# A vision tower on one core: the causal mask moves from TensorE to VectorE, and the rank inputs are computed with features in rows

## The chip, the cores and the metric

The kernel runs on one core of one Trainium2 chip. The metric is the device time of one execution in microseconds (us), the median of several executions. A core has TensorE (PE in the rows, with its weight loads as PEld), VectorE (DVE), ScalarE (ACT), GpSimd (POOL) and SyncE (SP), each with its own instruction stream. Streams wait for one another on semaphores only. PSUM, which TensorE writes, has eight banks.

## The reference, cut to what matters

The input is 128 images of 3x224x224. Each becomes 196 patch tokens through a first product, a layer norm, an exact GELU and a second product; a class token stands in front, so an image has 197 tokens of 192 features.

```
h = h + attn(layernorm(h))     # 12 heads of 16, causal mask, softmax, out projection
h = h + ffn(layernorm(h))      # despite its name a second attention, without a mask
# ffn: probs = softmax(xf @ Wg.T + bg) over 8 experts; the best two keep their weight (combine)
#      hA = xf @ A.T + ba                              (8 experts x rank 16 = 128 "rank inputs")
#      delta = 2 * ((hA * combine per expert) @ Bm + combine @ bb)
#      qkv = xf @ Wqkv.T + bqkv + delta, then attention and out projection
```

Everything is fp32 in the reference. The kernel computes scores from three bf16 parts of each query and key.

## The kernel before, in words

Two images make a pair; 64 pairs go through the kernel. An image is two row tiles, `a = 0` with 99 tokens and `a = 1` with 98. The two attentions are `s = 0` (causal) and `s = 1`. For each pair and attention there are twelve units of four heads: `u = 0..11`, of image `b = u // 6`, row tile `a = u // 3 % 2` and head group `u % 3`.

**Pass 1** (`pass1`, L706) computes the scores of a unit, queries in rows, into one of two PSUM slots `z` of two banks each. `maximum` (L1210) on VectorE takes each row's maximum with one reduction for the four heads. For `s = 0`, units with `a = 0` need 99 keys and units with `a = 1` need 197. Before its four matmuls such a unit issues `causal` (L697): two bf16 matmuls, identity times a mask of -1e9, that fill the diagonal block, on which the scores are then accumulated. `max_cut` (L1217) splits the twelve maxima of a row in three bf16 parts, `turn_max` (L726) transposes them, and `copy_mT` sends them into three rows of the queries. **Pass 2** (`pass2`, L737) computes the scores again, keys in rows, with the maximum already subtracted, ScalarE takes the exponential (`exps`), GpSimd zeroes what is masked (`zero`), and `av` multiplies with the values.

**Routing.** After the second layer norm `gate` (L648) computes, tokens in rows, 136 columns per tile: 128 rank inputs and 8 logits. `copy_gate` (ScalarE) brings them to SBUF (`gs`), `choose1` to `choose3` (VectorE) make the experts' weights `comb` and multiply them into the rank inputs (`hw`, L1286). `turn_hw` (L659) transposes `hw` and `comb` in eight transposes, `copy_hwT` (ScalarE) brings both to SBUF, and `qk2` and `v2` use them.

**Order.** Each engine has its own `body(i)`, written out by hand as one list, which runs as a loop over the pairs from i = 2 to 60 and is unrolled outside it. One pass through the bodies works on pairs `i - 1` to `i + 3` at once. TensorE's instructions run in the order of its list, each behind the semaphores that it names: a late result holds all that is listed behind its reader. A unit of pass 1 waits until the unit that last used its slot has been reduced. Pass 1 of attention 0 (pair `i + 2`) stands at the end of the body, mixed with `qk2_start` and `qk2` (pair `i + 1`) and the last steps of attention 1 (pair `i`); the next body begins with `patch`, `av` and `pass2` of attention 0, the second of which waits for the twelfth maximum. SP's list issues the transfers of the query and key parts (`stack`), of sums and heads (`pack_sums`, `pack_heads`) and the stores; GpSimd's issues the image loads (`load_x`) and cuts the parts (`cut_mid`, `cut_lo`).

Of the kernel before, what the change touches and what calls it, by code (L numbers as in the profile page):

```python
# [24 lines left out]
BF16 = mybir.dt.bfloat16  # L25
# [79 lines left out]
def vit_tower(nc, x, w1, b1, w2, lnp, wqkv1, wo1, wgl, wqkv2, wlora, wo2, ident, identb, masks, marks, rank8, out):  # L105
    with ExitStack() as ctx:
# [6 lines left out]
        def cnt2(name, per):  # L113
# [18 lines left out]
        mask_s = sb("mask_s", [HALF + 1, 2, HALF + 1], BF16)  # L132
# [13 lines left out]
        hw = sb("hw", [HALF + 1, 4, ER])  # L146
# [29 lines left out]
        gs = sb("gs", [HALF + 1, 4, ER + EXPERTS])  # L176
# [56 lines left out]
        gate_mm = cnt("gate_mm", 2)  # L233
        gate_copied = cnt("gate_copied", 2)
# [6 lines left out]
        hwT_copied = cnt("hwT_copied", 2)  # L241
# [11 lines left out]
                     (wgl_s[:, :, :], wgl), (rank_s[:, :], rank8), (wlora_s[:, :], wlora), (wo_s[1][:, :, :], wo2)]  # L253
# [17 lines left out]
        def _(sp):  # L271
# [59 lines left out]
            def body(i):  # L331
# [4 lines left out]
                if live(i0):  # L336
                    stack(1, i0, 1, 1)
                    stack(1, i0, 2, 0)
                    stack(1, i0, 1, 2)
                    stack(1, i0, 2, 1)  # L340
                    stack(1, i0, 2, 2)
                if live(i_1):
                    pack_heads(1, i_1)
                    pack_sums(1, i_1)
                    save_inverse(1, i_1)
                    spread_sums(1, i_1)
# [7 lines left out]
                if live(i2):  # L354
                    stack(0, i2, 0, 0)
                    stack(0, i2, 1, 0)
                    stack(0, i2, 0, 1)
                    stack(0, i2, 1, 1)
                    stack(0, i2, 0, 2)
                    stack(0, i2, 1, 2)  # L360
                    stack(0, i2, 2, 0)
                    stack(0, i2, 2, 1)
                    stack(0, i2, 2, 2)
# [30 lines left out]
        def _(pool):  # L394
# [64 lines left out]
            def body(i):  # L459
# [5 lines left out]
                if live(i0):  # L465
                    cut_lo(1, i0, 2)
                if live(i1):
# [3 lines left out]
                    zero(i1, 1, 1)  # L471
                if live(i2):
                    rsqrt(0, i2, 0)
                if live(i1):
                    zero(i1, 2, 0)
                    zero(i1, 2, 1)
# [4 lines left out]
                if live(i3):  # L481
                    load_x(i3, 0, 1)
# [16 lines left out]
                if live(i3):  # L499
                    load_x(i3, 1, 1)  # L500
                if live(i0):
                    keep(1, i0)
                if live(i3):
                    load_x(i3, 0, 2)
                if live(i1):
                    divide(0, i1)
                if live(i2):
                    cut_mid(0, i2, 0)
                    cut_lo(0, i2, 0)
                    cut_mid(0, i2, 1)  # L510
                    cut_lo(0, i2, 1)
                if live(i1):
# [3 lines left out]
                if live(i3):  # L516
                    load_x(i3, 0, 3)
                if live(i1):
                    rsqrt(2, i1, 1)
                if live(i3):  # L520
                    load_x(i3, 1, 2)
# [3 lines left out]
                if live(i1):  # L525
                    cut_mid(1, i1, 0)
                    cut_lo(1, i1, 0)
                    cut_mid(1, i1, 1)
                    cut_lo(1, i1, 1)
                if live(i3):  # L530
                    load_x(i3, 1, 3)
                if live(i1):
                    cut_mid(1, i1, 2)
# [21 lines left out]
        def _(pe):  # L555
# [92 lines left out]
            def gate(n, b, *held):  # L648

                pe.wait_ge(n2T_copied.sem, n2T_copied.at(n, b + 1))  # L650
                released(pe, held)
                for a in range(2):
                    cols = image_cols(b, a * TR, (a + 1) * TR)
                    dst = ps[0:TR, 6 + b, 256 * a:256 * a + ER + EXPERTS]
                    pe.matmul(dst, nT2[0:FC, 0, cols], wgl_s[0:FC, 0, :], start=True, stop=False)
                    mm = pe.matmul(dst, nT2[0:FC + 1, 1, cols], wgl_s[0:FC + 1, 1, :], start=False, stop=True)
                mm.then_inc(gate_mm.sem, 1)

            def turn_hw(n, *held):  # L659

                pe.wait_ge(hw_done.sem, hw_done.at(n, 1))
                released(pe, held)
                for t in range(4):
                    pe.transpose(ps[0:ER, 4, t * TR:(t + 1) * TR], hw[:, t, :], id_s[0:TR, 0:TR])
                    mm = pe.transpose(ps[0:1 + EXPERTS, 5, t * TR:(t + 1) * TR], comb[:, t, :], id_s[0:TR, 0:TR])
# [10 lines left out]
            def qk2(n, m):  # L676

                if m == 0:
                    pe.wait_ge(hwT_copied.sem, hwT_copied.at(n, 2))
# [5 lines left out]
            def v2(n, b, *held):  # L685
                pe.wait_ge(hwT_copied.sem, hwT_copied.at(n, 2))
# [9 lines left out]

            def causal(z, a, which):  # L697

                r = ROWS[a]
                for k in range(2):  # L700
                    dst = ps[0:r, 2 * z + k, 0:2 * TOK].rearrange("p (h c) -> p h c", h=2)
                    pe.matmul(dst[:, :, a * ROWS[0]:a * ROWS[0] + r], idb_s[0:r, 0:r],  # L702
                              mask_s[0:r, which, 0:r].unsqueeze(1).to_broadcast([r, 2, r]), start=True, stop=False,
                              skip_group_check=True)

            def pass1(s, n, u, z, *held):  # L706
# [9 lines left out]
                if s == 0:  # L716
                    causal(z, a, a)
                for h in range(GH):
# [3 lines left out]
                                   Ks[s][0:SR, hd, image_cols(b, 0, keys)], start=(s == 1), stop=True,  # L722
                                   skip_group_check=(s == 0))
# [51 lines left out]
            def body(i):  # L775
# [7 lines left out]
                if live(i_1):  # L783
                    av(1, i_1, 5, ((mT_copied[0], i1, 1), (hwT_copied, i0, 2), (av_copied[1], i_1, 4),))
# [6 lines left out]
                if live(i1):  # L791
                    pass2(0, i1, 1, 0, 0, ((exp_done[0], i1, 1),))
# [706 lines left out]
```

## Time and profile before

| what | value |
|---|---|
| median of 3 runs | 4671.45 us (4667.93 to 4684.93) |
| the profiled execution, its span | 4658.95 us, 4657.3 us |
| mean granted clock of TensorE | 0.979 |
| PE busy, share of the span | 95% |
| DVE, ACT, POOL busy | 66%, 51%, 40% |
| DMA | 444.65 MB, 95 GB/s |

The share of a busy engine is a mean over the whole span. A repeated body shows itself as the same instruction at a fixed distance in time. Two figures are taken from a timeline: the duration of one record, and the distance from the start of one record to the start of the next, which for pipelined instructions is shorter than the duration and is what a stream of them costs. A fp32 matmul leaves two records, a transpose or a bf16 matmul one.

### The profile page before, as it was taken

Reading aid. Unit: us, or ns where it says so; the run is one execution under the profiler, and the core shown is the slowest. Engines: PE = TensorE matmul, PEld = TensorE weight load, DVE = VectorE, ACT = ScalarE, POOL = GpSimd, SP = SyncE. Lnnn points to the kernel's source line nnn. Section 1 sums busy time; section 2 is a strip of 40 time slices with the busy share of each in tenths; the row PEclk is TensorE's granted clock in tenths of the full one; section 3 lists DMA queues with packets and bytes.
Section 4 is the critical chain, followed back from the end, with each engine's and each line's share of the span. In section 5 each row is a group of like instructions: output and inputs, shape, how many; then the busy total and the mean of one; then the engine's idle time right before and its main releaser. Section 6 shows DMA issues by size and latency. Waiting matters only on the chain.

```text
span 4657.3 us, 126372 instructions
## 1 busy us (share of the span) xinstructions
PE 4409.7 (95%) x40576; PEld 3577.2 (77%) x40576; DVE 3072.0 (66%) x7502; ACT 2391.4 (51%) x4414; POOL 1881.4 (40%) x3092
## 2 busy tenths in 40 slices
PE   4899999999999999999999999999999999999996
PEld 3677777877877877877777877877787877877874
DVE  3566666767666667667667766666667667666753
ACT  1454555555554555555555555555555555555552
POOL 3343433434433433434433433433444434433431
PEclk7899999999999999999999999999999999999997
DMA  3455555555555555555555555555555555555542
GB/s 65 84 94 98 97 98 97 102 98 99 102 96 94 101 100 98 102 98 99 95 99 97 102 100 95 100 99 93 100 101 95 102 101 96 101 100 97 101 81 43
DMA packets 512581, 444.65 MB, mean 95 GB/s; under 512 B 117695, under 2 KB 487495, under 8 KB 512528
## 3 DMA queue, kind: packets, MB, share of 16 engines
q1 hardware_dynamic: 468816, 337.76, 42.0%
q0 software_dynamic: 32768, 101.88, 11.3%
q10 hardware_dynamic: 10944, 4.33, 0.7%
q8 instruction: 31, 0.51, 0.1%
q14 instruction: 22, 0.18, 0.0%
HBM read 143.28 MB, written 21.80 MB: 35 GB/s over the span
## 4 chain that ended last, share of the span: by engine, by line
PE 78%; DVE 8%; issue 5%; ACT 3%; POOL 2%; SPq 1%; DMA 1%; ACTq 0%; POOLq 0%; DVEq 0%
PE ps L568 11%; PE ps L769 11%; PE ps L721 9%; PE ps L748 9%; PE ps L638 6%; PE ps L618 4%; PE ps L627 4%; PE ps L702 3%; ACT P L1022 2%; PE ps L673 2%; PE ps L682 2%; PE ps L683 2%; PE ps L603 2%; DVE mx L1214 2%; PE ps L594 2%
## 5 line engine op out<-in xcount | busy, mean ns | idle before, releaser
L1214 DVE TENSOR_REDUCE mx<-ps 98x4 f32<-98x788 f32 (+2 forms) x1536 | 1294.9, 868 | 507.4 <-PE ps L721 504.1
L1022 ACT ACTIVATE P<-ps 99x788 f32<-99x788 f32 (+2 forms) x1536 | 1087.9, 743 | 412.3 <-PE ps L748 388.5
L721 PE MATMUL ps<-Ks,Qs 96*98 96x197 bf16 (+2 forms) x6144 | 720.9, 244 | 48.9 <-ACT P L1022 24.7
L418 POOL CAST parts<-rest 128x396 bf16<-128x396 f32 x384 | 198.4, 517 | 1385.5 <-DVE rest L1207 1385.4
L748 PEld LDWEIGHTS ps<-Qs,Ks 99*99 99x99 bf16 (+1 forms) x6144 | 542.3, 126 | 209.1 <-issue 102.7
L748 PE MATMUL ps<-Qs,Ks 99*99 99x197 bf16 (+2 forms) x6144 | 673.2, 243 | 11.6 <-DVE mx L1214 2.5
L769 PE MATMUL ps<-P,V 128*32 128x197 f32 x12288 | 611.5, 317 | 15.0 <-POOL P L455 14.3
L721 PEld LDWEIGHTS ps<-Ks,Qs 96*99 96x99 bf16 (+1 forms) x6144 | 555.8, 128 | 90.6 <-ACT P L1022 34.1
L568 PE MATMUL ps<-w_s,xb 128*98 128x192 f32 x3072 | 591.1, 343 | 0.0
L568 PEld LDWEIGHTS ps<-w_s,xb 128*98 128x98 f32 x3072 | 548.1, 258 | 1.1
L987 ACT ACTIVATE parts<-ps 128x396 bf16<-128x396 f32 x384 | 192.6, 502 | 529.6 <-PE ps L683 354.1
L769 PEld LDWEIGHTS ps<-P,V 128*32 128x32 f32 x12288 | 323.2, 109 | 181.5 <-issue 53.6
L1012 ACT ACTIVATE O<-ps 128x197 f32<-128x197 f32 x768 | 249.6, 334 | 343.5 <-PE ps L769 338.1
L455 POOL TENSOR_SCALAR_AFFINE_SELECT P<-P 98x392 f32<-98x392 f32 x768 | 401.9, 540 | 4.7 <-ACT P L1022 4.6
L638 PE MATMUL ps<-wo_s,packed 96*99 96x192 f32 (+1 forms) x2048 | 384.2, 336 | 14.5 <-POOL packed L441 13.6
L411 POOL TENSOR_TENSOR rstd<-ve,half_s 99x2 f32<-99x2 f32 x384 | 273.0, 711 | 248.9 <-DVE ve L1186 240.4
L422 POOL TENSOR_TENSOR parts<-rest,parts 128x396 bf16<-128x396 f32 x384 | 359.7, 937 | 31.2
L638 PEld LDWEIGHTS ps<-wo_s,packed 96*99 96x99 f32 (+1 forms) x2048 | 322.5, 167 | 35.5 <-issue 14.5
L402 POOL DMA_DIRECT2D xb<-in_x x512 | 299.1, 584 | 111.8 <-PE ps L568 94.5
L993 ACT ACTIVATE V<-ps 99x384 f32<-99x384 f32 x256 | 125.7, 491 | 416.0 <-PE ps L694 221.4
L702 PE MATMUL ps<-mask_s,idb_s 99*99 99x198 bf16 (+1 forms) x1536 | 271.3, 259 | 65.0 <-issue 46.1
L441 POOL TENSOR_TENSOR packed<-packed,spread 96x792 f32<-96x792 f32 x128 | 238.4, 1863 | 145.3 <-issue 84.0
(107 smaller groups left out, 6629.4 us busy)
## 6 DMA issues: line engine op xcount, KB each, us to landing
Qs<-parts SPq DMA_DIRECT2D x768, 99.0 KB, 3.5
Ks<-parts SPq DMA_DIRECT2D x768, 99.0 KB, 3.7
xb<-in_x POOLq DMA_DIRECT2D x384, 196.0 KB, 4.2
Qs<-parts SPq DMA_DIRECT2D x768, 49.5 KB, 3.5
Ks<-parts SPq DMA_DIRECT2D x768, 49.5 KB, 3.3
packed<-O SPq DMA_DIRECT2D x512, 74.2 KB, 2.6
spread<-inv_dram SPq DMA_DIRECT2D x512, 74.2 KB, 2.4
xb<-in_x POOLq DMA_DIRECT2D x128, 189.0 KB, 4.6
```

Of the source, the lines that this page charges most:

```text
L402: pool.dma_start(xb[PATCH * c:PATCH * (c + 1), b, :, 0:IMG - skip], img[min(c, 2), :, :, skip:IMG]).then_inc(x_in[b].sem, 16)
L411: pool.tensor_tensor(rstd[which][:, 2 * b:2 * b + 2, :], ve[which][:, 2 * b:2 * b + 2, :], half_s[:, 0:2, :], ALU.pow).then_inc(rstd_done[ ...
L422: pool.tensor_tensor(parts[s][:, m, 2, :], rest[:, m, :], parts[s][:, m, 1, :], ALU.subtract).then_inc(lo_done[s].sem, 1)
L455: pool.affine_select(late[:, :, first:first + HALF], late[:, :, first:first + HALF], pattern=[[0, GH], [1, HALF]], compare_op=ALU.is_ge, f ...
L568: mm = pe.matmul(dst, xb[:, b, 7 * a:7 * a + 7, q:q + PATCH * (GRID - 1) + 1:PATCH], w1_s[:, q, :], start=False, stop=(q == STEPS - 1))
L638: mm = pe.matmul(ps[0:TR, 6 + b, a * D:(a + 1) * D], packed[s][0:k, c, image_cols(b, a * TR, (a + 1) * TR)], wo_s[s][0:k, c, :], start=(c ...
L702: pe.matmul(dst[:, :, a * ROWS[0]:a * ROWS[0] + r], idb_s[0:r, 0:r], mask_s[0:r, which, 0:r].unsqueeze(1).to_broadcast([r, 2, r]), start=T ...
L721: mm = pe.matmul(dst, Qs[s][0:SR, hd, tile_cols(2 * b + a)], Ks[s][0:SR, hd, image_cols(b, 0, keys)], start=(s == 1), stop=True, skip_grou ...
L748: mm = pe.matmul(ps[0:r, 2 * z + h // 2, c0 + lo:c0 + TOK], Ks[s][0:SR + PARTS, hd, tile_cols(2 * b + a)], Qs[s][0:SR + PARTS, hd, image_c ...
L769: mm = pe.matmul(ps[32 * h:32 * h + 32, bank, lo:TOK], V[s][:, 2 * b + a, GH * g + h, :], P[:, (2 * v + a) % 4, h * TOK + lo:(h + 1) * TOK ...
L1022: nc.scalar.activation(dst, score_slot(z, ROWS[a], lo, TOK - lo), ACT.Exp, scale=SCALE).then_inc(exp_done[s].sem, 1)
L1214: dve.tensor_reduce(mx[0:ROWS[a], b, a, GH * g:GH * (g + 1)].rearrange("p (k h) -> p k h", k=2), score_slot(z, ROWS[a], 0, keys), AX_X, AL ...
```

## The change

Five edits, and a new order of all five lists.

- `causal` and its 24 matmuls a pair are gone. For `s = 0` `maximum` issues four `tensor_tensor_reduce` in place of one reduction: each adds a mask row tile (fp32, over 99 or 197 keys, in SBUF) to one head's scores in PSUM, writes the sum to a tile `masked` that nobody reads, and leaves the maximum in one column of `mx`. The unit first waits for the maxima of two units before, which used the same half of `masked`.
- `gate` computes the logits alone, 8 columns for each of four tiles, into one bank, and `choose1` reads them from PSUM. `copy_gate` is gone.
- `expert_in` computes the 128 rank inputs with features in rows: two fp32 matmuls of 396 columns. `copy_hA` (ScalarE) brings them to SBUF.
- `turn_hw` transposes only `comb`, in four transposes. `copy_comb` copies the result twice (9x396 each). `spread_comb` is one fp32 matmul of 396 columns that gives each of the 128 rank rows its expert's weight, and `weigh` (VectorE) multiplies it with the rank inputs into `hwT`. The multiplication at L1286 and the 128-row part of `copy_hwT` are gone.
- SP issues the parts of a block in the order in which they are listed, no longer middle before low.

```
-            def causal(z, a, which):
-                r = ROWS[a]
-                for k in range(2):
...
-                if s == 0:
-                    causal(z, a, a)
...
             def maximum(s, n, u, z):
...
+                if s == 1:
+                    dve.tensor_reduce(mx[...], score_slot(z, ROWS[a], 0, keys), AX_X, ALU.max).then_inc(max_done[s].sem, 1)
+                    return
+                r, half = ROWS[a], GH * (u % 2)
+                if u > 1:
+                    dve.wait_ge(max_done[s].sem, max_done[s].at(n, u - 1))
+                elif later(n):
+                    dve.wait_ge(max_done[s].sem, max_done[s].at(n - 1, 11 + u))
+                hold_wait(dve)
+                for h in range(GH):
+                    last = dve.tensor_tensor_reduce(masked[0:r, half + h, 0:keys],
+                                                    ps[0:r, 2 * z + h // 2, (h % 2) * TOK:(h % 2) * TOK + keys],
+                                                    mask_s[0:r, a, 0:keys], 1.0, -BIG, ALU.add, ALU.max,
+                                                    accum_out=mx[0:r, b, a, GH * g + h:GH * g + h + 1])
+                last.then_inc(max_done[s].sem, 1)
...
+            def gate(n, *held):
+                pe.wait_ge(n2T_copied.sem, n2T_copied.at(n, 2))
+                released(pe, held)
+                for t in range(4):
+                    cols = slice(t * TR, (t + 1) * TR)
+                    dst = ps[0:TR, 6, t * EXPERTS:(t + 1) * EXPERTS]
+                    pe.matmul(dst, nT2[0:FC, 0, cols], wgl_s[0:FC, 0, ER:], start=True, stop=False)
+                    mm = pe.matmul(dst, nT2[0:FC + 1, 1, cols], wgl_s[0:FC + 1, 1, ER:], start=False, stop=True)
...
+            def expert_in(n, *held):
...
+                pe.matmul(ps[0:ER, 7, 0:PT], wgl_s[0:FC, 0, 0:ER], nT2[0:FC, 0, :], start=True, stop=False)
+                pe.matmul(ps[0:ER, 7, 0:PT], wgl_s[0:FC + 1, 1, 0:ER], nT2[0:FC + 1, 1, :],
+                          start=False, stop=True).then_inc(hA_mm.sem, 1)
+            def spread_comb(n, *held):
+                pe.wait_ge(combT_copied.sem, combT_copied.at(n, 1))
+                released(pe, held)
+                pe.matmul(ps[0:ER, 5, 0:PT], sel_s[:, :], combT[:, :], start=True, stop=True).then_inc(sel_mm.sem, 1)
             def turn_hw(n, *held):
-                pe.wait_ge(hw_done.sem, hw_done.at(n, 1))
+                pe.wait_ge(comb_done.sem, comb_done.at(n, 1))
...
-                    pe.transpose(ps[0:ER, 4, t * TR:(t + 1) * TR], hw[:, t, :], id_s[0:TR, 0:TR])
...
+            def weigh(n):
+                dve.wait_ge(sel_mm.sem, sel_mm.at(n, 1))
+                dve.wait_ge(hA_copied.sem, hA_copied.at(n, 1))
+                dve.wait_ge(combT_copied.sem, combT_copied.at(n, 2))
...
+                dve.tensor_tensor(hwT[:, :], ps[0:ER, 5, 0:PT], hA[:, :], ALU.mult).then_inc(hw_done.sem, 1)
```

The end of TensorE's list after the change, from `gate` on (`s` first, unit or step last; s = 0 is pair i + 2, `qk2` pair i + 1, s = 1 pair i):

```
gate, pass2(1: 3,0), expert_in, pass2(1: 3,1), av(1: 2), pass2(1: 4,0), pass2(1: 4,1), v1, turn_hw,
pass1(0: 0), pass1(0: 1), av(1: 3), pass1(0: 2), qk2_start 0, pass2(1: 5,0), spread_comb, pass1(0: 3), pass1(0: 4),
qk2 0, pass2(1: 5,1), qk2_start 1, pass1(0: 5), pass1(0: 6), qk2_start 2, pass1(0: 7), qk2 1, pass1(0: 8), qk2 2,
pass1(0: 9), turn_max(0: image 0), av(1: 4), pass1(0: 10), pass1(0: 11)
next body: patch, av(1: 5), pass2(0: 0,0), pass2(0: 0,1), turn_max(0: image 1), patch, ...
```

and of VectorE's:

```
copy_x, choose1, choose2, choose3, maximum(0: 0), (0: 1), (0: 2), weigh, (0: 3), (0: 4), remainder(1: 0), (0: 5), (0: 6), (0: 7),
max_cut(0: image 0), (0: 8), remainder(1: 1), (0: 9), remainder(1: 2), (0: 10)
next body: maximum(0: 11), max_cut(0: image 1), copy_x, moments, ...
```

Before, `gate` stood in two parts around `av(1: 1)`; `av(1: 3)`, `pass2(1: 5,0)` and `qk2_start 0` stood ahead of `pass1(0: 0)`, and `turn_hw` behind `pass1(0: 1)`. The first `patch` of a body waits for `remainder(1: 2)` in both. Further moves: SP sends `pack_sums` ahead of `pack_heads` for attention 1, and VectorE's `invert` stands ahead of that attention's first maximum; GpSimd issues one image load earlier, cuts two middle parts before two low ones, and `cut_mid(1: 2)` has moved across the body's edge.

## Rows read from the trace of the kernel before

**Rows 1.** The page's busy time of each engine, share of the span, instructions.
```profile
PE 4409.7 (95%) x40576; PEld 3577.2 (77%) x40576; DVE 3072.0 (66%) x7502; ACT 2391.4 (51%) x4414; POOL 1881.4 (40%) x3092
```

**Rows 2.** Busy us by stretch: length, PE, PEld, DVE, ACT, POOL, clock, DMA, GB/s.
```profile
1288.00:1976.00 688.00, 670.92 (x6209) 546.01 (x6208) 470.06 (x1145) 364.86 (x673) 287.28 (x476) 0.99 0.56 98
...
2058.80:2075.50 16.70, 16.44 (x150) 12.38 (x150) 12.89 (x24) 4.49 (x11) 4.85 (x7) 1.00 0.47 73
```

**Rows 3.** Chain of waits, the same step in two bodies: start, us, what.
```profile
2003.71 2.13 PE ps L568 x12
...
2072.49 2.12 PE ps L568 x12
```

**Rows 4.** TensorE's timeline at the body's edge: start, us, line, operation.
```profile
2050.38 0.40 PE L655 MATMUL ps<-wgl_s,nT 96*99 96x136 f32 x2
2050.61 0.40 PE L656 MATMUL ps<-wgl_s,nT 97*99 97x136 f32 x2
...
2058.80 0.34 PE L702 MATMUL ps<-mask_s,idb_s 99*99 99x198 bf16 x2
2058.97 0.35 PE L721 MATMUL ps<-Ks,Qs 96*99 96x99 bf16 x4
...
2059.53 0.27 PE L664 MATMUL ps<-id_s,hw 99*128 99x99 f32 x1
...
2060.22 0.34 PE L702 MATMUL ps<-mask_s,idb_s 99*99 99x198 bf16 x2
...
2061.10 0.86 PE L673 MATMUL ps<-nT,wqkv_s 96*128 96x396 f32 x2
2061.79 0.34 PE L702 MATMUL ps<-mask_s,idb_s 98*98 98x196 bf16 x2
...
2072.33 2.28 PE L568 MATMUL ps<-w_s,xb 128*98 128x192 f32 x12
2074.54 0.88 PE L769 MATMUL ps<-P,V 128*32 128x197 f32 x16
2075.34 0.73 PE L748 MATMUL ps<-Qs,Ks 99*99 99x197 bf16 x8
2076.00 0.27 PE L732 MATMUL ps<-idb_s,mxp 99*36 99x99 bf16 x2
```

**Rows 5.** VectorE's timeline over the same time.
```profile
2054.16 0.19 DVE L1257 TENSOR_REDUCE gm<-gs 99x4 f32<-99x32 f32 x1 [1.99 <-ACT gs L1038]
...
2057.45 0.69 DVE L1286 TENSOR_TENSOR hw<-gs,comb 99x512 f32<-99x512 f32 x1
2059.36 1.05 DVE L1214 TENSOR_REDUCE mx<-ps 99x4 f32<-99x396 f32 x2 [1.22 <-PE ps L721]
...
2067.75 0.56 DVE L1207 TENSOR_TENSOR rest<-ps,parts 128x396 f32<-128x396 f32 x1
2068.23 1.04 DVE L1214 TENSOR_REDUCE mx<-ps 99x4 f32<-99x396 f32 x2
...
2071.93 1.86 DVE L1214 TENSOR_REDUCE mx<-ps 98x4 f32<-98x788 f32 x2
2073.94 0.18 DVE L1222 TENSOR_SCALAR mxp<-mx 99x24 bf16<-99x24 f32 x1 [0.15 <-DVE mx L1214]
...
2074.80 0.77 DVE L1296 COPY xb<-xb 32x1176 f32<-32x1176 f32 x1
...
2078.66 0.63 DVE L1180 BATCH_NORM_STATS2 st<-ps 98x6 f32<-98x192 f32 x2 [2.14 <-PE ps L568]
2079.44 0.25 DVE L1184 BATCH_NORM_AGGREGATE mv<-st 98x2 f32<-98x6 f32 x2 [0.15 <-DVE st L1180]
```

**Rows 6.** VectorE's groups by shape: busy, mean ns of one, idle before.
```profile
L1180 DVE BATCH_NORM_STATS2 st<-ps 98x6 f32<-98x192 f32 x256 | 80.4, 356 | 166.8 <-PE ps L568 161.6
...
L1184 DVE BATCH_NORM_AGGREGATE mv<-st 98x2 f32<-98x6 f32 x256 | 31.7, 165 | 19.4 <-DVE st L1180 17.8
```

More of the change, by code:

```diff
@@ L465, in body @@
                 if live(i0):
+                    cut_mid(1, i0, 2)
                     cut_lo(1, i0, 2)
@@ L508, in body @@
                     cut_mid(0, i2, 0)
+                    cut_mid(0, i2, 1)
                     cut_lo(0, i2, 0)
-                    cut_mid(0, i2, 1)
                     cut_lo(0, i2, 1)
+                if live(i3):
+                    load_x(i3, 0, 2)
                 if live(i1):
@@ L646, in turn_n2 @@
                 turn(n2, b).then_inc(n2T_mm.sem, 1)
[L648 to L657, printed above, removed]
@@ L666, in turn_hw @@
+            def turn_hw(n, *held):
+                pe.wait_ge(comb_done.sem, comb_done.at(n, 1))
+                released(pe, held)
+                for t in range(4):
+                    mm = pe.transpose(ps[0:1 + EXPERTS, 4, t * TR:(t + 1) * TR], comb[:, t, :], id_s[0:TR, 0:TR])
                 mm.then_inc(hwT_mm.sem, 1)
@@ L721, in pass1 @@
                     mm = pe.matmul(dst, Qs[s][0:SR, hd, tile_cols(2 * b + a)],
-                                   Ks[s][0:SR, hd, image_cols(b, 0, keys)], start=(s == 1), stop=True,
-                                   skip_group_check=(s == 0))
+                                   Ks[s][0:SR, hd, image_cols(b, 0, keys)], start=True, stop=True)
                 mm.then_inc(p1_mm[s].sem, 1)
@@ L882, in body @@
                 if live(i0):
-                    av(1, i0, 0, ((av_copied[0], i1, 5), (av_copied[1], i_1, 5),))
+                    pass2(1, i0, 2, 0, 0, ((exp_done[1], i0, 3),))
+                    av(1, i0, 1, ((mT_copied[1], i0, 2),))
                     pass2(1, i0, 2, 1, 1, ((exp_done[1], i0, 4),))
                 if live(i1):
-                    gate(i1, 0)
+                    gate(i1, ((n2T_copied, i1, 1),))
                 if live(i0):
-                    av(1, i0, 1, ((mT_copied[1], i0, 2),))
                     pass2(1, i0, 3, 0, 0, ((exp_done[1], i0, 5),))
                 if live(i1):
-                    gate(i1, 1)
+                    expert_in(i1, ((n2T_copied, i1, 2),))
                 if live(i0):
@@ L1343, in body @@
                 if live(i0):
+                    maximum(1, i0, 7, 1)
                     maximum(1, i0, 8, 0)
-                    maximum(1, i0, 9, 1)
                 if live(i_1):
@@ L1371, in body @@
                 if live(i2):
-                    maximum(0, i2, 0, 1)
-                    maximum(0, i2, 1, 0)
-                    maximum(0, i2, 2, 1)
+                    maximum(0, i2, 0, 0)
+                    maximum(0, i2, 1, 1)
+                    maximum(0, i2, 2, 0)
+                if live(i1):
+                    weigh(i1)
+                if live(i2):
                     maximum(0, i2, 3, 0)
@@ L1478 @@
         late = np.where(seq[a][None, :] > seq[a][:, None], f(-1e9), f(0))
-        masks[0:r, a, 0:r] = late
+        masks[0:r, a, ROWS[0] * a:ROWS[0] * a + r] = late
     marks = np.ones((2, PT), f)
```

260 lines of the change are left out of this document (136 added, 124 removed).

## The prediction

> **What bounds the kernel now.** I read the page's busy times first, then a table by stretch, then the chain of waits, then the timelines of TensorE and VectorE side by side. On the page the reader sees TensorE busy 95% of the span and VectorE 66% [rows 1]. By stretch, in the middle of the run TensorE is busy 670.92 of 688.00 us at a granted clock of 0.99 [rows 2]: 97.5%, so what it does not wait for it computes, and work taken from it is worth its full length unless another engine comes late. The chain shows one body: the same step at 2003.71 and at 2072.49, 68.78 us apart [rows 3]. The change falls into the stretch of pass 1 of attention 0, from 2058.80 to 2075.50. There VectorE is already busy 12.89 of 16.70 us, 77% and not the mean 66%, beside TensorE's 16.44 [rows 2]. This stretch decides.
>
> All sums below are for one pair, on the clock of the body that ends at 2076.00, the start of `turn_max` for image 1 [rows 4]; a later or earlier 2076.00 is a longer or shorter body. They are taken times 64 pairs. The profiled execution took 4658.95 us with a span of 4657.3; the median of the runs shown is 4671.45, 0.3% more, and I add the change to the median.
>
> **TensorE, part by part.** `causal`: from its first record to the unit's own first, 2058.80 to 2058.97, 0.17 us; twelve units are about 2.1 us, removed. `gate` before: 0.23 us from 2050.38 to 2050.61 for one matmul (two records), eight are 1.84. `turn_hw`: eight transposes from 2059.53 to 2060.22 are 0.69, and half go: 0.35 removed. A fp32 matmul of 396 columns costs 0.69 (2061.10 to 2061.79); `expert_in` adds two, 1.38, and `spread_comb` one, 0.69 (all [rows 4]). The new `gate` has eight matmuls with 8 moving columns, which no row shows. Its upper bound is today's 1.84, since it moves 8 columns in place of 136. From below: a transpose's one record, with as many or more columns to load and 99 to move, comes every 0.086; matmuls of pass 1, four records in about 0.17 to 0.19 (2058.97 to the next unit), are nearer 0.044. Sixteen records give 0.7 to 1.4; I take 1.0. Sum: -2.1 - 0.35 - 0.84 + 1.38 + 0.69 = -1.2 us (-1.5 to -0.4). With nothing else late, that is 64 x -1.2 = -77 us.
>
> **VectorE, where the work goes.** Two reductions of 396 elements take 1.05, two of 788 take 1.86 [rows 5]: 0.525 and 0.93 each, 1.033 ns an element. Twelve units are 8.7 us. The new instruction is not in the trace, so it is priced in two terms. The first reads PSUM and a second input and writes a tile: `remainder` does that, and from 2067.75 to the next start at 2068.23 it costs 0.48 for 396 elements, 0.071 over the elements' 0.409 [rows 5]. The reduction with a small result, BATCH_NORM_STATS2, agrees: two in 0.63, one alone 0.356, so 0.274 for 192 elements, 0.076 over [rows 5, 6]. I take 0.073. The second term is the maximum, written to another tile than the sum. Priced as nothing it is the lower end; priced as one more small instruction in a stream it is what the second of two BATCH_NORM_AGGREGATE costs, 0.25 - 0.165 = 0.085 [rows 5, 6]; and if it and its successor wait for the end of what is before them, the pair costs 0.151 (`remainder`'s duration 0.56 less 0.409) plus 0.165. Over the elements, per instruction: 0.073, 0.158 or 0.316. I take 0.158, because short instructions that need nothing of each other follow at 0.085 in these rows. Then a unit with 99 keys costs 4 x (0.102 + 0.158) = 1.04 and one with 197 costs 4 x (0.204 + 0.158) = 1.45, twelve 14.9 us: 6.2 more than before. The wait for the unit two before is met by order and costs nothing.
>
> The Trainium skill, "VectorE: DVE Perf Modes", section "Two Vector instructions with no wait between them", says that an instruction which also writes out its accumulator is two, the main one and an accumulator read; by it the lower end does not occur and the sum stands as it is. No run here shows it, so that end keeps a chance.
>
> **Routing.** The chain through VectorE from 2054.16 to `comb`, done before 2057.45, is 3.3 us [rows 5]; it now starts without `copy_gate`, for which it waited 1.99, and between `gate` and its reader `turn_hw` TensorE has four `pass2` (1.32), `av` (0.80), `expert_in` (1.38) and `v1`, over 3.5 us, so it hides; without that cover 1 to 2 us would appear. L1286 (0.69) gives way to `weigh`, priced as `remainder`, 0.48, but `weigh` now stands among the maxima. ScalarE, busy 4.49 of 16.70 us there [rows 2], hides its copies.
>
> **The stretch, laid end to end.** `pass1(0: 0)` began at 2058.80 with `causal`. Moved behind it: `av` 0.80, one `pass2` 0.33, `qk2_start` 0.69; `gate` shrinks by 0.84; added ahead: `expert_in` 1.38 and four transposes 0.35. It begins at 2057.87, and the first maximum 0.39 later as now (2058.97 to 2059.36 [rows 4, 5]), at 2058.26. From there VectorE has, up to the end of the tenth maximum, six units of 1.04, four of 1.45, `weigh` and two `remainder` at 0.48, and `max_cut` at 1.0 (2073.94 to 2074.80 plus its 0.15 of idle [rows 5]): 14.5 us, 2072.7. TensorE's own work up to the twelfth unit is 13.53 (2058.80 to 2072.33) - 2.1 - 0.69 + 0.80 + 0.69 + 0.33 + 0.69 = 13.25 us, done at 2071.1. So VectorE binds, and TensorE, which may be only two slots ahead, waits with all that is listed behind. `remainder(1: 2)` ends at 2073.2 and releases `patch`, which was at 2072.33. Then `patch` 2.21, `av` 0.80, `pass2` 0.33 [rows 4] bring the second `pass2` to 2076.6 instead of 2075.7; the last two maxima end at 2076.1, `max_cut` at 2077.1, and `turn_max` goes at 2077.1 instead of 2076.00. That is +1.1 us a pair, 64 x 1.1 = 70 us: **4740 us**.
>
> What is behind it on VectorE moves along and has cover: `copy_x` and `moments` wait for `patch`, with 2.14 us of idle ahead of them now (2078.66 [rows 5]). I cost at nothing the SP and GpSimd moves: the queues only reorder transfers, their readers stand a stretch further on, and GpSimd is 40% busy [rows 1]. `cut_mid(1: 2)` keeps its place behind its `remainder`. Cover gone, a late image load or `invert` would hold VectorE by part of one maximum, about 1 us a pair; both are bounded below by nothing, since no engine waits on them now in this stretch.
>
> **Rivals.**
> *TensorE stays the bound (faster).* If the maximum comes out with the main instruction, at 0.073 over the elements, units cost 0.70 and 1.11, VectorE reaches the end of the tenth at 2069.3, before TensorE's 2071.1, and the 1.2 us are gained: 4671 - 77 = 4594. It turns where the cost over the elements falls to about 0.13: 40 instructions up to the tenth maximum times 0.027 are the 1.1 us. For it: TensorE's 97.5%. Against it: two tiles are written.
> *It cancels.* At 0.12 to 0.14 the end stays near 2076.00, TensorE's relief goes into waits for maxima: 4650 to 4695. The Trainium skill, "VectorE: DVE Perf Modes", section "The TRN2 errata", has 120 cycles plus the elements for an instruction that reads PSUM; by it the units would cost an estimated 0.91 and 1.32 and the change lies here. BATCH_NORM_STATS2's 0.274 is below that form's 0.325 [rows 5, 6].
> *Each waits for the one before (much slower).* At 0.316, 40 instructions x 0.158 are 6.3 us more up to the tenth maximum, and the last two end after TensorE's work, another 0.9: +8.3 us a pair, 64 x 8.3 = 530, 5200 us. Against it: all streams in rows 5 overlap. A half of it, at 0.2 over the elements, gives 4860.
>
> **How the numbers follow.** Forecast 0.34 (its own range 4695 to 4800), faster 0.36 over a wider spread with no single mechanism beyond its bound, cancels 0.19, waiting 0.11. The forecast's cost term is the one nearest to rows, so its time is given, although both signs are nearly as likely. Less than 0.5%, about 23 us, can't be told from no change in this kernel. Below 4570 would need more than TensorE's relief; above 4850 half of the waiting case: I leave about 0.2 outside. Faster 0.36, same 0.19, slower 0.45.
>
> **What would show it.** Right: in the stretch VectorE without gaps, the new instruction four times in 1.04 and 1.45, TensorE idle with a wait on the maximum's line ahead of the last units and of `patch`, the body near 69.9 us. Wrong: gaps on VectorE that wait for pass 1, and a body of 67.6 us. The new `gate` is right at about 1.0 us, and `turn_hw` should not wait. An idle TensorE outside this stretch, or a clock below 0.97, would mean that something else moved.

## The result and the profile after

The kernel after takes 4793.38 us (median of 4 runs, 4789.18 to 4814.12), beside 4670.99 of the kernel before: a ratio of 1.0254 (1.0225 to 1.0283), 122 us or 1.9 us a pair slower. The forecast was 4740. Its sign is right, but the next rows show that the step it rests on, VectorE holding TensorE up in the stretch, did not happen. The profiled execution took 4791.81 us.

The page of the kernel after: busy times; DMA queues (packets, MB, share of 16 engines); DMA issues (count, KB, us to landing).

```profile
PE 4439.3 (93%) x39168; PEld 3421.2 (71%) x39168; DVE 3287.7 (69%) x12878; ACT 2385.9 (50%) x4350; POOL 1931.2 (40%) x3092
...
q1 hardware_dynamic: 468816, 337.76, 48.1%
q0 software_dynamic: 32768, 101.88, 13.2%
...
Ks<-parts SPq DMA_DIRECT2D x768, 99.0 KB, 4.3
xb<-in_x POOLq DMA_DIRECT2D x384, 196.0 KB, 5.2
```

The same rows of the page of the kernel before, which were not read for the forecast:

```profile
q1 hardware_dynamic: 468816, 337.76, 42.0%
q0 software_dynamic: 32768, 101.88, 11.3%
...
Ks<-parts SPq DMA_DIRECT2D x768, 99.0 KB, 3.7
xb<-in_x POOLq DMA_DIRECT2D x384, 196.0 KB, 4.2
```

TensorE is busy 93% of the span instead of 95% [rows 1]. The two large queues moved the same bytes in the same packets, but these took 61.3% of the DMA engines' span where they had taken 53.3%.

VectorE's timeline of the kernel after (start, us, line, operation, idle before it), at attention 0's first maxima and later in the body:

```profile
2040.39 0.26 DVE L1242 CUSTOM_DVE_ANT_0 masked<-ps,mask_s 99x99 f32<-99x99 f32 x1 [2.45 <-PE ps L728]
2040.57 0.08 DVE L1242 DVE_READ_ACCUMULATOR2_ANT mx<- 99x1 f32 x1
2040.57 0.26 DVE L1242 CUSTOM_DVE_ANT_0 masked<-ps,mask_s 99x99 f32<-99x99 f32 x1
2040.75 0.08 DVE L1242 DVE_READ_ACCUMULATOR2_ANT mx<- 99x1 f32 x1
...
2043.61 0.57 DVE L1324 TENSOR_TENSOR hwT<-ps,hA 128x396 f32<-128x396 f32 x1 [0.93 <-PE ps L676]
2044.27 0.36 DVE L1242 CUSTOM_DVE_ANT_0 masked<-ps,mask_s 98x197 f32<-98x197 f32 x1
2044.56 0.08 DVE L1242 DVE_READ_ACCUMULATOR2_ANT mx<- 98x1 f32 x1
2044.56 0.36 DVE L1242 CUSTOM_DVE_ANT_0 masked<-ps,mask_s 98x197 f32<-98x197 f32 x1
...
2052.67 0.36 DVE L1242 CUSTOM_DVE_ANT_0 masked<-ps,mask_s 98x197 f32<-98x197 f32 x1 [0.40 <-PE ps L728]
...
2068.54 0.43 DVE L1264 RECIPROCAL tot<-tot 108x44 f32<-108x44 f32 x1 [3.88 <-DMA tot<-O]
```

The new instruction is two in the records, a main one and a read of 0.08 us. But the next main one starts together with the read: the distance from start to start is 0.18 us for 99 keys and 0.285 for 197, 0.08 over the elements at 1.033 ns. The units cost 0.73 and 1.14 us, not 1.04 and 1.45, and VectorE has gaps: 0.40 us for pass 1, and 0.93 ahead of `weigh` for `spread_comb` (L676). It does not bind this stretch. The last row lies outside it: `invert`, which the change put ahead of attention 1's first maximum, waits 3.88 us for that attention's sums, with the maxima queued behind it. In total from 1000 to 3500 us (us, times, longest), before and after:

```profile
DVE tot L1233 <- DMA tot<-O: 24.6, 36, 0.7
...
DVE tot L1264 <- DMA tot<-O: 130.4, 34, 4.1
```

That is 0.7 us a body before and 3.8 after.

TensorE's timeline of the kernel after, at `gate`, at the edge of the stretch, and at attention 1's first scores:

```profile
2033.14 0.26 PE L660 MATMUL ps<-wgl_s,nT 96*99 96x8 f32 x2
...
2034.49 0.52 PE L754 MATMUL ps<-Qs,Ks 99*99 99x197 bf16 x4
...
2054.63 1.61 PE L573 MATMUL ps<-w_s,xb 128*98 128x192 f32 x8
...
2068.09 0.54 PE L728 MATMUL ps<-Ks,Qs 96*99 96x197 bf16 x4 [0.94 <-DMA Ks<-parts]
```

`gate` takes 1.35 us (2033.14 to 2034.49). From its start to `patch` it is 21.49 us in this body; in the body read for the forecast it was 21.95, from 2050.38 to 2072.33 [rows 4], and an `av` of 0.80 has since moved ahead of `gate`. Between these two bodies, like for like, the stretch is 0.34 us longer, not 1.1. But the body read for the forecast, 68.78 us long, was one of the shortest: the mean of 50 is 69.88. Taken as means over all these bodies the stretch is 22.93 us before and 21.86 + 0.80 = 22.66 after (22.59 before in the 46 bodies that ran at 2.4 GHz throughout), so it hardly changed. The time was lost elsewhere: the last row is a wait outside the stretch, on a transfer that TensorE does not wait for in the kernel before.

The waits of the kernel after, TensorE from 1000 to 3500 us, some 34.6 bodies (line, what it waited for: us in total, times, longest):

```profile
PE ps L728 <- DMA Ks<-parts: 24.3, 27, 1.0
PE ps L728 <- ACT P L1034: 16.6, 41, 0.7
PE ps L728 <- DVE mx L1242: 16.0, 35, 0.5
PE ps L728 <- DVE mx L1232: 15.2, 34, 0.6
PE ps L728 <- issue: 9.9, 16, 1.2
PE ps L643 <- ACT nT L991: 8.6, 35, 0.2
PE ps L643 <- ACT V L1005: 8.3, 35, 0.2
```

The masked maxima (L1242) hold TensorE 16.0 / 34.6 = 0.46 us a body, less than the transfers into Ks (0.70). The longest waits of the kernel before, same window, some 35.8 bodies:

```profile
PE ps L702 <- issue: 24.2, 27, 2.0
PE ps L721 <- ACT P L1022: 14.0, 36, 0.4
PE ps L732 <- DVE mxp L1227: 9.6, 35, 0.7
```

The first of them stands at the mask matmuls, where the stretch of the forecast begins; "issue" means that the profile names nothing that TensorE waits for. The body read for the forecast did not have it.

To see all of it, I laid out TensorE's records in slots: from one matmul's start to the next one's, put down to the function that issued the first; idle behind a record's end goes to the function that comes next. Means per body in us, over 49 to 51 bodies between 700 and 4300 us. "At 1.2 GHz" is the time for which the granted clock was at the lower of its two levels. The first two columns are the kernels, the others the experiments by number.

```
                     before  after    e1     e2     e6     e9    e10    e11
mask matmuls           2.88   0      0      2.48   0      0      0      0
pass 1, attention 0    3.33   4.99   6.62   3.44   4.39   4.62   4.98   5.59
pass 1, attention 1    5.19   6.40   5.20   5.22   5.78   5.49   5.48   5.64
gate, rank, turn_hw    2.70   4.02   2.88   4.11   2.66   3.90   4.02   4.10
all else              55.78  56.76  56.82  55.76  56.32  56.05  55.97  56.33
body                  69.88  72.17  71.52  71.01  69.15  70.06  70.45  71.66
at 1.2 GHz             0.55   0.00   2.86   0.07   0.27   0.14   0.00   1.04
```

The mask matmuls' 2.88 us (2.22 of work, 0.66 of waits ahead of them) went; 1.66 came back in attention 0's scores (0.94 of it idle time ahead of them), 1.32 is the rank edit, 1.21 came up in attention 1's scores and 0.98 in the rest. That is the +2.29.

### The profile page after: what moved, and what is told of

It is laid out like the page before. It is cut to its first block, busy times and chain, and to the rows that moved or that the text cites. A ratio compares the mean times of both kernels' runs of the same rounds, so it can differ in the third digit from the quotient of the medians.

```text
span 4790.0 us, 129846 instructions
## 1 busy us (share of the span) xinstructions
PE 4439.3 (93%) x39168; PEld 3421.2 (71%) x39168; DVE 3287.7 (69%) x12878; ACT 2385.9 (50%) x4350; POOL 1931.2 (40%) x3092
## 3 DMA queue, kind: packets, MB, share of 16 engines
q1 hardware_dynamic: 468816, 337.76, 48.1%
## 4 chain that ended last, share of the span: by engine, by line
PE 67%; DMA 7%; SPq 7%; DVE 7%; issue 5%; ACT 3%; POOL 3%; DVEq 0%; ACTq 0%; POOLq 0%
PE ps L728 9%; PE ps L643 8%; PE ps L754 7%; SPq L290 7%; PE ps L775 6%; PE ps L623 6%; DMA Ks<-parts 5%; PE ps L573 4%; PE ps L632 4%; DVE masked L1242 3%; PE ps L700 3%; PE ps L701 3%; PE ps L608 2%; PE ps L691 2%; PE ps L712 2%
## 5 line engine op out<-in xcount | busy, mean ns | idle before, releaser
L1034 ACT ACTIVATE P<-ps 99x788 f32<-99x788 f32 (+2 forms) x1536 | 1114.0, 744 | 569.1 <-PE ps L754 551.7
L1242 DVE CUSTOM_DVE_ANT_0 masked<-ps,mask_s 99x99 f32<-99x99 f32 (+1 forms) x3072 | 747.4, 308 | 261.5 <-PE ps L728 249.6
L728 PE MATMUL ps<-Ks,Qs 96*98 96x197 bf16 (+2 forms) x6144 | 706.4, 245 | 204.0 <-DMA Ks<-parts 61.2
L728 PEld LDWEIGHTS ps<-Ks,Qs 96*99 96x99 bf16 (+1 forms) x6144 | 525.4, 126 | 505.3 <-issue 160.9
L1232 DVE TENSOR_REDUCE mx<-ps 99x4 f32<-99x788 f32 (+1 forms) x768 | 726.2, 966 | 88.4 <-PE ps L728 87.5
L754 PE MATMUL ps<-Qs,Ks 99*99 99x197 bf16 (+2 forms) x6144 | 699.3, 243 | 25.3 <-DMA Qs<-mT 13.6
L459 POOL TENSOR_SCALAR_AFFINE_SELECT P<-P 98x392 f32<-98x392 f32 x768 | 459.4, 606 | 5.4 <-ACT P L1034 2.3
L643 PE MATMUL ps<-wo_s,packed 96*99 96x192 f32 (+1 forms) x2048 | 401.6, 339 | 45.2 <-ACT V L1005 15.3
L1216 DVE TENSOR_SCALAR n<-h,mv,rstd 99x192 f32<-99x192 f32 x512 | 254.4, 538 | 86.5 <-POOL rstd L415 85.6
```

What stands on the lines that cost most here:

```text
L459: pool.affine_select(late[:, :, first:first + HALF], late[:, :, first:first + HALF], pattern=[[0, GH], [1, HALF]], compare_op=ALU.is_ge, f ...
L643: mm = pe.matmul(ps[0:TR, 6 + b, a * D:(a + 1) * D], packed[s][0:k, c, image_cols(b, a * TR, (a + 1) * TR)], wo_s[s][0:k, c, :], start=(c ...
L728: mm = pe.matmul(dst, Qs[s][0:SR, hd, tile_cols(2 * b + a)], Ks[s][0:SR, hd, image_cols(b, 0, keys)], start=True, stop=True)
L754: mm = pe.matmul(ps[0:r, 2 * z + h // 2, c0 + lo:c0 + TOK], Ks[s][0:SR + PARTS, hd, tile_cols(2 * b + a)], Qs[s][0:SR + PARTS, hd, image_c ...
L1034: nc.scalar.activation(dst, score_slot(z, ROWS[a], lo, TOK - lo), ACT.Exp, scale=SCALE).then_inc(exp_done[s].sem, 1)
L1232: dve.tensor_reduce(mx[0:ROWS[a], b, a, GH * g:GH * (g + 1)].rearrange("p (k h) -> p k h", k=2), score_slot(z, ROWS[a], 0, keys), AX_X, AL ...
```

## The experiments

Each ratio is to the kernel before as it ran beside that run: 4687 us for e1 to e4, 4655 for e5 to e8, 4663 for e9 to e12. The expectations are in us around 4671, so a distance of some 15 us from a range means nothing.

**One part alone, in the order of before (e1, e2), both in that order (e3), and the order of after with one list put back (e4).** The theories of these four were "the order" (the loss lies in the new lists) and "the maxima" (it lies in the new instruction).

e1, the mask edit alone:

```diff
-                if s == 0:
-                    causal(z, a, a)
...
-                dve.tensor_reduce(mx[...], score_slot(...), AX_X, ALU.max)
+                for h in range(GH):
+                    last = dve.tensor_tensor_reduce(masked[...], ps[...], mask_s[...], 1.0, -BIG, ALU.add, ALU.max, accum_out=mx[...])
```

> The kernel before with one edit alone: VectorE adds the mask with the maximum, the causal matmuls are gone, all lists keep their order. Theory of the order (the loss of the change lies in the new order of the lists, not in the maxima): the new instruction costs 0.182 us for 99 keys and 0.284 for 197 from start to start, so VectorE gets 2.5 us a pair more and has room for it, TensorE loses 2.1 us of work: 1 to 2 us a pair less, 4545 to 4610 us. Theory of the maxima (the longer maxima are what the change lost by, as forecast): about 1 us a pair more, 4710 to 4750 us.

4752.68 us, 1.015 (1.01 to 1.0201) times before. Slower by itself, in an order where no list had changed: the theory of the order falls as it was put. Taken on 4671 the ratio gives 4741, within the range of the maxima; their mechanism is only half there. TensorE's timeline at attention 0's first scores, and the windows up to them and behind (length, PE, PEld, DVE, ACT, POOL busy, clock, DMA share, GB/s):

```profile
2033.94 0.55 PE L711 MATMUL ps<-Ks,Qs 96*99 96x99 bf16 x8 [1.30 <-issue]
...
2036.12 0.59 PE L711 MATMUL ps<-Ks,Qs 96*98 96x197 bf16 x4 [0.34 <-DVE mx L1214]
2036.50 1.57 PE L674 MATMUL ps<-nT,wqkv_s 96*128 96x396 f32 x2
```

```profile
2020.00:2033.90 13.90, 12.40 (x136) 9.39 (x134) 7.36 (x25) 9.63 (x19) 3.11 (x5) 1.00 0.93 117
2033.90:2040.00 6.10, 5.52 (x33) 3.77 (x34) 4.54 (x39) 0.99 (x2) 0.00 (x0) 0.72 0.00 0
```

TensorE waits 0.34 us for a maximum, as the theory has it, but first 1.30 us for something that the profile does not name, while the DMA engines are 93% busy; they fall silent as it goes on. After that idle time the granted clock is 0.72 over 6.1 us, a mean of stretches at 2.4 and at 1.2 GHz, and two records of 396 columns take 1.37 us (2036.50 to 2037.87) instead of 0.69 [rows 4]. Attention 0's first unit waits 1.12 us a body (0.66 before), and 2.86 us a body run at 1.2 GHz (0.55 before). Not every body does so: 27 of 49 have no time at 1.2 GHz, and their mean is 69.97 us, beside 69.54 for the 46 such bodies of 50 in the kernel before. The other 22 take 73.4, so most of e1's loss lies in the bodies that lost the clock.

e2, the rank edit alone:

```diff
-            def gate(n, b, *held):
+            def gate(n, *held):           # 8 columns, four tiles
+            def expert_in(n, *held):      # 2 matmuls of 396 columns
+            def spread_comb(n, *held):    # 1 matmul of 396 columns
```

> The kernel before with the other edit alone: rank inputs with features in rows, experts' weights spread by a matmul; the mask stays on TensorE and the lists keep their order as far as they can (spread_comb ahead of the second qk2_start, weigh behind the fourth maximum). By TensorE's work alone, with the new gate at 1.34 us: -0.5 - 0.35 + 1.38 + 0.69 = +1.2 us a pair, 4750 us by the theory of the order as well as by a theory that TensorE's added work is the loss. Theory of the maxima: the edit hides beside them, 4660 to 4690 us.

4729.39 us, 1.0101 (1.0063 to 1.014), 20 below the number of the theory of the order and 40 above the range of the maxima. TensorE pays 1.41 us more for these functions and waits 0.40 less at the mask matmuls; the body is 1.13 longer, 72 us over 64 pairs, where the ratio of the medians gives 47.

e3, both edits in the order of before:

> Both edits in the order of the lists before. Theory of the order: the sum of the two edits on TensorE, -2.1 + 1.2 = -0.9 us a pair, with some waits 4600 to 4670 us, clearly below the changed kernel's 4793. Theory of the maxima: within 1% of the changed kernel, 4745 to 4840 us.

4924.60 us, 1.0492 (1.0444 to 1.0541), over both ranges. The two edits alone would multiply to 1.0253. The new lists are no burden in sum: they take half of this away. Of e3's body of 74.01 us 5.26 are at 1.2 GHz.

e4, the kernel after with SP's list of before:

> The changed kernel with SP's list of the kernel before (blocks in their fixed order, heads ahead of sums for attention 1). If the order of the transfers makes the first unit of attention 1 wait for its keys (0.94 us of idle in the changed kernel's body): that wait goes, 0.9 us a pair, about 4735 us. If the transfers end late because they start late and run slower, whatever their order: 4780 to 4805 us. Theory of the maxima: no change, 4793 us.

5113.11 us, 1.0894 (1.0843 to 1.0945); all expectations missed by over 300. Its waits on VectorE and on TensorE, same window as above:

```profile
DVE tot L1264 <- DMA tot<-O: 250.2, 32, 8.2
```

```profile
PE ps L728 <- DVE mx L1232: 104.2, 52, 3.3
```

`invert` now waits 7.8 us a body for its transfer, and TensorE 3.2 for the maxima queued behind it. So the order of SP's transfers, which I had priced at nothing, is worth 6% here, and it is the old order that is worse: it sends the heads ahead of the sums, while `invert` stands ahead of the maxima in VectorE's new list. The kernel after with `invert` back behind the first maximum was not run.

**Places, turns, early arrival (e5 to e8).** Since e1 was slow with unchanged lists, three theories: the new tile moves the others to addresses with slower transfers; the longer units of maxima bind, passed from bank to bank; or TensorE, with less to do, comes to the scores before the transfers have landed, sits, and goes on at a low clock.

e5, the kernel before with a pad in the place of the new tiles:

```diff
         mask_s = sb("mask_s", [HALF + 1, 2, HALF + 1], BF16)
+        sb("pad", [HALF + 1, 1872])
```

> The kernel before, with nothing changed but an unused tile of 7488 bytes a partition put behind the mask, so that every later tile lies where the mask edit alone puts it. Theory of the places (the transfers into Qs, Ks and xb run slower at the new addresses, which makes the mask edit alone slow): 4735 to 4760. Theory of the turns (a unit of four masked maxima, 1.14 us and a semaphore each way, is longer than the 0.97 us in which TensorE fills the next one, and the two banks pass it on): 4660 to 4690, as before. Theory of the early arrival (TensorE without its mask matmuls comes to attention 0's first scores before the transfers have landed, sits for 1.3 to 1.8 us, and runs behind that at a clock of 0.72): 4660 to 4690.

4657.15 us, 1.002 (0.9989 to 1.0051). The theory of the places falls.

e6, the kernel before without the mask of pass 1 (the first two lines of e1's diff; the maxima, which only shift the exponentials, are of unmasked scores):

> The kernel before without the causal mask of pass 1: no mask matmuls on TensorE and the plain maximum on VectorE, so the maxima are those of unmasked scores. Theory of the turns: the mask matmuls' 2.1 us a pair go and nothing replaces them, 4671 less 64 x 2.1 = 4537, 4530 to 4580. Theory of the early arrival: the wait for the transfers and the low clock come all the same, 4660 to 4750. Theory of the places: the addresses are those of before, so 4530 to 4580 as well; the run before this one tells it from the turns.

4637.04 us, 0.9961 (0.9942 to 0.998): 18 us less, in none of the ranges. The mask matmuls are gone and nothing is in their place, yet of 2.88 us a body the kernel keeps 0.73. TensorE's waits, 1000 to 3500 us:

```profile
PE ps L710 <- ACT P L1010: 32.8, 69, 0.6
PE ps L720 <- DVE mxp L1215: 22.0, 36, 0.7
PE ps L710 <- issue: 16.6, 21, 1.7
```

TensorE comes earlier to what ScalarE and VectorE have not finished; the same wait on ScalarE's P was 14.0 before, that on mxp 9.6. This is half of what the theory of early arrival says, with engines in the place of transfers. And e1 less e6, the same TensorE work with dearer maxima, is 2.37 us a body: so the dearer maxima do cost that much in this order, 2.23 of it in attention 0's scores, with the longer wait of the first unit (0.48 to 1.12) and the lower clock in it. Between the bodies without time at 1.2 GHz the difference is 1.00 (69.97 and 68.97), so more than half of the 2.37 comes with the lower clock.

e7, the kernel after with the plain maximum in attention 0, unmasked:

```diff
-                if s == 1:
+                if s < 2:
                     dve.tensor_reduce(mx[...], score_slot(...), AX_X, ALU.max)
```

> The kernel after with attention 0's maxima as the plain reduction of the kernel before, over unmasked scores; the mask tiles keep their places. Theory of the turns: all of what the mask edit costs goes, while TensorE's saving stays; by the 3.9 us a pair between the mask edit alone (4753) and the kernel before less 2.1 us a pair, 4793 less up to 64 x 3.9 = 4545 to 4650. Theory of the early arrival: the wait ahead of the scores stays or grows, 4740 to 4800. Theory of the places: 4740 to 4800.

4824.99 us, 1.0357 (1.0309 to 1.0405), above every expectation. Taking the new instruction out of the kernel after makes it no faster.

e8, the kernel after with the mask back on TensorE:

> The kernel after with the mask edit undone: mask matmuls on TensorE, plain maximum on VectorE; all other tiles stay where the kernel after has them, and the order is its order. Theory of the turns: 4793 less 3.9 us and more 2.1 us a pair would be 4675; taken with the rank edit's share still in it, 4670 to 4730. Theory of the early arrival: TensorE comes 2.1 us a pair later to what waits for transfers, which the waits swallow: 4780 to 4830. Theory of the places: 4780 or more, since the addresses are those of after and TensorE has more to do.

4912.01 us, 1.0557 (1.0512 to 1.0602), beyond the theories of the turns and of the early arrival; "4780 or more" of the places holds, but e5 had ruled that theory out. As a forecast of the time the theory of the turns falls twice in the order of after. Its local cost does go: attention 0's scores are back at 3.36 us a body in e8, from 4.99. What goes there is lost elsewhere: the idle time ahead of `pass2` grows from 0.30 to 1.94 us a body, and 2.06 us run at 1.2 GHz. Of TensorE's waits in e8 this one was 5.5 us in the kernel after (`pass2`, there also waiting for Qs<-mT):

```profile
PE ps L766 <- DMA Qs<-mT: 62.0, 46, 1.8
```

It is a transfer that lands late, as the one into Ks is in the kernel after. The new list leaves it less cover: from the end of `turn_max` for image 0 to the first `pass2` that reads the result it is 7.7 us in the kernel before and 5.0 in the kernel after (means); in e8 it is 6.7, 1.7 of it idle. So the next runs are on the transfers.

**The transfers (e9 to e11).** e9, the kernel after with 29% of the bytes of x in its loop:

```diff
+                gs = GRID if isinstance(n, int) else 4
-                pool.dma_start(xb[..., b, :, 0:IMG - skip], img[min(c, 2), :, :, skip:IMG])
+                pool.dma_start(xb[..., b, 0:gs, 0:IMG - skip], img[min(c, 2), :, 0:gs, skip:IMG])
```

> The kernel after, whose loop loads only 4 of the 14 rows of patches of each image plane (29% of the bytes of x); all instructions stay. Theory of the crowded transfers (in the kernel after the loads of x run beside the stacks, the same bytes take 61% of the DMA engines' span where they took 53%, and attention 1's first scores wait 0.9 us a pair for Ks): that wait goes, and some of what follows it, 4690 to 4745. Theory of the issue list (the last stack transfer is issued too late by SP, whatever else is on the DMA engines): 4780 to 4800, with the wait for Ks at 0.6 us or more.

4678.89 us, 1.004 (1.0027 to 1.0052). Taken on 4671 the ratio gives 4690, the lower end of the range of the crowded transfers: 2.11 of the 2.29 us a body are gone. The page's queues and TensorE's waits:

```profile
q1 hardware_dynamic: 468816, 337.76, 34.6%
q0 software_dynamic: 17664, 34.81, 3.5%
```

```profile
PE ps L729 <- DVE mx L1243: 16.5, 36, 0.5
PE ps L729 <- DVE mx L1233: 14.0, 34, 0.4
PE ps L729 <- ACT P L1035: 12.0, 35, 0.3
```

No wait on Ks is left. The queue that carries the stacks moved all its bytes, and took 34.6% instead of 48.1%: its packets run faster with fewer bytes of x beside them. The wait on masked maxima stands where it was.

e10, the kernel after with a quarter of attention 1's stack bytes:

```diff
+                        cols = PT if s == 0 or isinstance(n, int) else TR
-                        sp.dma_start(dst[..., heads, :], parts[s][rows, m, r, :])
+                        sp.dma_start(dst[..., heads, 0:cols], parts[s][rows, m, r, 0:cols])
```

> The kernel after, whose loop moves only the first of the four token tiles of attention 1's parts into Qs and Ks (a quarter of those bytes; attention 0's stay whole). Theory of the crowded transfers: the wait for Ks goes, the sums of attention 1 land earlier (VectorE waits 3.8 us a pair for them), 4690 to 4745. Theory of the issue list: the transfers still end 2 us or more behind the last issue, and the 24 issues of about 0.6 us are unchanged, so the gain is less than half of the wait, 4765 to 4795.

4690.03 us, 1.0052 (1.0026 to 1.0078), at the lower end of the range of the crowded transfers. All issues stand, so the issue list is not the cause. VectorE's wait for `tot` fell from 130.4 to 63.5 us:

```profile
DVE tot L1265 <- DMA tot<-O: 63.5, 35, 2.2
```

e11, the kernel after with GpSimd's list of before:

> The kernel after with GpSimd's list of the kernel before: its loads of x and its cuts of parts stand where they stood. Theory of the crowded transfers: the loads' share of the DMA engines goes back from 13.2% towards 11.3%, the stacks land earlier; but the cuts are again in the old order while SP's list asks in the new one, so the time lies between 4740 and 4830. Theory that GpSimd's list costs nothing, as forecast: 4780 to 4810.

4761.59 us, 1.0218 (1.0191 to 1.0245), within the first range; the interval touches that of the kernel after. The queues take 41.3% and 11.9%, close to the 42.0% and 11.3% of before, and the wait for Ks at attention 1 is gone. Another has come (the last line):

```profile
q1 hardware_dynamic: 468816, 337.76, 41.3%
q0 software_dynamic: 32768, 101.88, 11.9%
...
PE ps L727 <- issue: 35.1, 30, 2.1
```

Attention 0's first unit now waits 0.91 us a body (0.37 in the kernel after), and 1.04 us a body run at 1.2 GHz. So GpSimd's list does set the crowding, but undoing it gives back only 0.51 of the 2.29 us: the wait moves to the other attention.

**e12, two neighbours swapped in e6:**

```diff
-                    pass1(1, i0, 0, 1, ...)
                     patch(i2, 1, 1)
+                    pass1(1, i0, 0, 1, ...)
...
-                    turn_max(0, i2, 0, ...)
                     pass1(0, i2, 7, 1, ...)
+                    turn_max(0, i2, 0, ...)
```

> The kernel before without the causal mask of pass 1 (4637, with unmasked maxima), and two neighbours swapped in TensorE's list: the second patch of the second image goes ahead of attention 1's first scores, and unit 7 of attention 0's scores goes ahead of the turning of the first maxima. Theory that the saved 2.9 us a pair are handed back in waits that other work can cover: the waits of 0.56 and 0.61 us a pair at these two places go, 64 x 1.2 = 75 us less, 4560 to 4600. Theory that the waits only move on to the next place: 4620 to 4645.

4681.83 us, 1.0028 (0.9997 to 1.0059): slower than e6, above both expectations. VectorE's maxima hold TensorE 38.7 us at these scores, where e6 lists none, and the wait at attention 0's first unit grew from 0.48 to 0.78. e6, which leaves out the mask in the maxima, stays the fastest kernel of the study.

```profile
PE ps L710 <- DVE mx L1202: 38.7, 70, 0.9
```

## Why the prediction came out as it did, step by step

- **TensorE's work**, forecast -1.2 us a pair. By the slots, work alone: -2.22 for the mask, -0.62 for `gate` (1.96 to 1.34), +1.36 and +0.86 for the two new functions, -0.28 for `turn_hw`: -0.90. Right within its bounds. The rank terms were forecast at +0.88 together and are +1.32 by the slots, since `gate` was taken at 1.0 and is 1.35, and `spread_comb` at 0.69 and is 0.86; by e2's median they cost 0.7 us a pair (47 us). "Worth its full length unless another engine comes late" is where it failed: e6 shows that of 2.88 us, 2.22 of them work, only 0.73 arrive.
- **The price of the new instruction**, 0.158 us over the elements, is the first step that failed. It is 0.08, the end that the prediction called lower. The Trainium skill, "VectorE: DVE Perf Modes", section "Two Vector instructions with no wait between them", is borne out, since the records do show two instructions; my conclusion from it, that the lower end can't occur, is not, since the second starts together with the next first. By the Trainium skill, "VectorE: DVE Perf Modes", section "The TRN2 errata", the units were estimated at 0.91 and 1.32. Measured are 0.73 and 1.14, and the measurement decides.
- **VectorE binds the stretch, +1.1 us**: it did not. VectorE has gaps there, which the prediction named as the sign against it. The stretch did not grow by that: its mean went from 22.93 to 22.66 us. By its own condition (a cost over the elements below 0.13) the first rival, 4594, should then have come. It did not either: waits at attention 0's scores and the rank edit took up what the mask matmuls left, and 1.21 us were lost at attention 1's scores and 0.98 in the rest.
- **The moves on SP and GpSimd, "at nothing", at most about 1 us a pair**: the second step that failed. Taking bytes out of these transfers gives back 2.1 us a body (e9) or 1.7 (e10). Put back by themselves, GpSimd's list gives back 0.5 (e11) and SP's costs another 6% (e4), so neither list alone is the loss. I argued that no engine waited on them in the stretch; the readers that did wait, attention 1's first scores and `invert`, stand elsewhere.
- **The time**, 4740 for 4793, and its sign are luck: two errors met, a VectorE loss that was not there, and a transfer loss that was left out. "The body near 69.9 us", the sign of being right, was built on a body of 68.78; the kernel before already has that mean, and the kernel after has 72.17. The sign that the prediction gave for a different cause, an idle TensorE outside the stretch, is what the trace shows.

Shown are the price of the instruction, the cost of the rank edit, and that the kernel after gets most of its loss back when either x or the stacks move fewer bytes. That the new lists bring the crowding is shown for GpSimd's list by the share of the DMA engines (e11), but with that share back e11 keeps 1.78 of the 2.29 us, so the crowding alone does not explain the loss, and a list that keeps both attentions from waiting was not found. Open is how much the kernel before would gain from smaller loads of x: that was not run, so the 2.1 us are an upper bound for what the crowding adds. Open as well is why the small transfer of mT takes longer in e8 than in the kernel after.

## What to carry to other kernels

In a kernel whose work is laid out to meet its transfers just in time, a saving on the busiest engine is worth only what its next waits leave of it: take the saving out alone, with nothing in its place, before pricing what replaces it. Read more than one body before a sum of 1 us is built on it: in the kernel before they differ by more than that. When lists of transfers change, list every reader and what stands queued behind it, and compare how long the same bytes took, not only who waited for them in the trace of before. An instruction that leaves two records is priced by the distance between starts in a stream.

## What was not expected of the hardware

- The maximum of a masked row of scores costs 0.18 us for 99 keys and 0.285 for 197 from start to start; its separate read of 0.08 us runs under the next one.
- A fp32 matmul with 8 moving columns and 99 loaded ones takes 0.17 us in a stream (two records), against 0.23 with 136 moving columns [rows 4].
- The same bytes in the same packets took 53% of the DMA engines' span before and 61% after; those of the stacks' queue took 48.1% after and 34.6% with fewer bytes of x beside them (e9).
- After 1.30 us of idle TensorE ran for 6.1 us at a mean granted clock of 0.72 (e1); in e4 and e3 5.5 and 5.3 us a body were at 1.2 GHz. In the kernel after none were, although it waits 0.94 us at attention 1's first scores.
